# A graph kernel on one Trainium2 core: in the first convolution, 52 of 782 edge tiles come from products with comparison tiles instead of gathers

### Which function is being tuned?

```python
h = x @ W                                   # 6250 x 128 rows
norm = dinv[s] * dinv[d]
msg = h[s] * norm[:, None]                  # one row per edge
out = jax.ops.segment_sum(msg, d, num_segments=num_nodes)
x = gcn_conv(_layernorm(x), W1, b1, src, dst, NUM_NODES)
x = jax.nn.relu(x)
x = gcn_conv(x, W2, b2, src, dst, NUM_NODES)
```

### What was edited?

Of the tiles from 152 on, four in every 52 (152 to 155, 204 to 207, ... 776 to 779: 13 *quads*, 52 tiles) are no longer gathered by POOL in convolution 0. Their rows are selected by products:

- DVE adds `b2` to `xs` in seven pieces in turn 0, SP saves `xs` to HBM (`t_xb`, 6.4 MB), and at group 6 loads the whole table `t_gcn[0]` (3.2 MB) in its place. At turn 8 (`SPLIT`) ACT and DVE split the table into three bf16 parts whose sum is the f32 value (21 casts on ACT, 14 subtractions on DVE, 128x896 each).
- For a quad, the source numbers of its 512 edges are loaded to all partitions and copied to PSUM (`src_place`). For each of the 49 node tiles (a *block*), DVE compares them with the tile's node numbers (128x512, bf16 out, one of six buffers `one_of`), and PE multiplies each of the three parts with it, 3 products of 512 columns, all 147 of a quad adding into one PSUM bank. ACT copies the bank to SBUF, PE turns it upright in four transposes, and ACT writes it into the four ring slots.
- The 637 blocks are spread over turns 9 to 93, seven or eight in each, behind the turn's own products. After the last one, ACT's queue reloads `xs`.
- The gathers come in groups of 8, 8, 8, 8, 8, 8, 4, in both convolutions, with ten semaphores in turn; `fetch` and `freed` follow from that with more small operations. In convolution 0 ACT clears the banks of turn q+1 ahead of its other work in turn q. Convolution 1 gathers all 782 tiles as before.

The diff, cut to its core:

```diff
+OPEN_TURNS = ETP // 8
+RING = 72
+PERIOD = 52
+QUAD = 4
+PARTS_OF = 7
+PLACES = 10
+BUNCHES = [(PERIOD * q + 8 * j, min(8 if j < PARTS_OF - 1 else QUAD, ET - PERIOD * q - 8 * j))
+           for q in range(-(-ET // PERIOD)) for j in range(PARTS_OF) if PERIOD * q + 8 * j < ET]
+WAITS_FROM = next(i for i, (t, n) in enumerate(BUNCHES) if t + n > RING)
+FIRST_QUAD = 2
+QUAD_TILES = [t for t, n in BUNCHES if t % PERIOD == PERIOD - QUAD and n == QUAD][FIRST_QUAD:]
+QUADS = len(QUAD_TILES)
+BLOCKS = QUADS * NT
+HOTS = 6
+SPLIT = 8
...
+        t_xb = nc.dram_tensor("t_xb", (P, NT * D), F32, kind="Internal").ap()
...
+                    for j in range(WAITS_FROM, WAITS_FROM + PARTS_OF):
+                        end = BUNCHES[j][0] + BUNCHES[j][1] - RING
+                        many = len(range(j, len(BUNCHES), PARTS_OF))
+                        v.tensor_copy(freed[:, j:len(BUNCHES):PARTS_OF], krow[:, end:end + PERIOD * (many - 1) + 1:PERIOD]).then_inc(c.sem, c.up())
...
+                    v.tensor_scalar(period, last_of, 1261.0, None, ALU.mult).then_inc(c.sem, c.up())
...
+                    v.tensor_scalar(period, period, 16, None, ALU.arith_shift_right).then_inc(c.sem, c.up())
+                    v.wait_ge(c.sem, c.value())
+                    v.scalar_tensor_tensor(fetch[:], period, -float(PERIOD), last_of, ALU.mult, ALU.add).then_inc(c.sem, c.up())
...
+                    v.tensor_scalar(fetch[:], fetch[:], 3, None, ALU.arith_shift_right).then_inc(c.sem, c.up())
+                    v.wait_ge(c.sem, c.value())
+                    v.scalar_tensor_tensor(fetch[:], period, float(PARTS_OF), fetch[:], ALU.mult, ALU.add).then_inc(c.sem, c.up())
...
+                    helped = conv == 0
+
+                    def by_pool(i):
+                        return not helped or BUNCHES[i][0] not in QUAD_TILES
+
+                    at_place, landed_by = [0] * PLACES, []
+                    for i, (_, many) in enumerate(BUNCHES):
+                        if by_pool(i):
+                            at_place[i % PLACES] += 16 * many
+                        landed_by.append(at_place[i % PLACES])
...
+                    if helped:
+                        HALF = NT * HID
+                        whole = xs_flat[:, 0:HALF]
+                        parts = [big[:, hot_at + 16 * P:hot_at + 16 * P + HALF // 2].bitcast(BF16),
+                                 xs_flat[:, HALF:HALF + HALF // 2].bitcast(BF16), xs_flat[:, HALF + HALF // 2:2 * HALF].bitcast(BF16)]
+                        one_of = [sb(f"one_of{k}", [P, QUAD * P], BF16, cv) for k in range(HOTS)]
...
+                        src_place = ps[5][:, 0:QUAD * P]
...
+                        def quad_place(k):
+                            return ps[4 + 2 * (k % 2)][:, 0:QUAD * P]
+
+                        def turn_of(b):
+                            return SPLIT + 1 + PERIOD // 4 * b // (2 * NT)
+
+                        turn_blocks = {}
+                        for m in range(BLOCKS):
+                            turn_blocks.setdefault(turn_of(m), []).append(m)
+                        uprights = {turn_of(k * NT + NT - 1) + 1: k for k in range(QUADS)}
...
-                        for p in range(HALVES):
-                            if p >= HALF_RING:
-                                g.load([freed_to], freed[0:1, p:p + 1])
+                        for i, (first_tile, many) in enumerate(BUNCHES):
+                            if not by_pool(i):
+                                continue
+                            if i >= WAITS_FROM:
+                                g.load([freed_to], freed[0:1, i:i + 1])
                                 g.reg_alu(freed_at, freed_to, 0, ALU.max)
                                 g.wait_ge(s_used.sem, s_used.base + g.snap(freed_at, min_val=0, max_val=STEPS))
...
+                            for e in range(first_tile, first_tile + many):
+                                g.indirect_dma_start(out=ring[:, e % RING, :], out_offset=None, in_=t_gcn[conv],
+                                                     in_offset=bass.IndirectOffsetOnAxis(ap=idx1[:, e:e + 1], axis=0)
+                                                     ).then_inc(s_row[i % PLACES].sem, 16)
...
+                        if helped:
+                            for g in range(NG):
+                                w = slice(g * GT * D, (g + 1) * GT * D)
+                                sp.wait_ge(s_dve.sem, s_dve.base + 2 + g)
+                                sp.dma_start(t_xb[:, w], xs_flat[:, w]).then_inc(s_saved.sem, 16)
+                        for i in range(len(BUNCHES)):
+                            if helped and i == SPLIT - 2:
+                                sp.wait_ge(s_saved.sem, s_saved.base + 16 * NG)
+                                sp.dma_start(whole.rearrange("p (n f) -> p n f", f=HID), t_gcn[conv].rearrange("(n p) f -> p n f", p=P)).then_inc(s_rows_in.sem, 16)
+                            if by_pool(i):
+                                sp.wait_ge(s_row[i % PLACES].sem, s_row[i % PLACES].base + landed_by[i])
+                            else:
+                                sp.wait_ge(s_helped.sem, s_helped.base + QUAD_TILES.index(BUNCHES[i][0]) + 1)
                             sp.sem_inc(s_c.sem, 1)
...
+                        def clear(q):
                             if q >= 2:
                                 a.wait_ge(s_added.sem, s_added.base + q - 1)
                             a.copy(sums(q), zero_sum[:, 0:1].unsqueeze(2).to_broadcast([P, GROUP, HID])).then_inc(s_clear.sem, 1)
...
+                        def stage(k):
+                            first_tile = QUAD_TILES[k]
...
+                            for h in range(2):
+                                at = first_tile + 2 * h
+                                a.dma_start(src_stage[h], src[at:at + 2, :].rearrange("t e -> (t e)").unsqueeze(0).to_broadcast([P, 2 * P])
+                                            ).then_inc(s_staged.sem, 16)
...
+                        def flatten(k):
+                            a.wait_ge(s_block.sem, s_block.base + (k + 1) * NT)
+                            if k:
...
+                            a.copy(turned_rows[:], quad_place(k)).then_inc(s_flat.sem, 1)
...
+                        def put_back(k):
...
+                            a.wait_ge(s_upright.sem, s_upright.base + k + 1)
+                            if first_tile >= RING:
+                                a.wait_ge(s_used.sem, s_used.base + GROUP * ((first_tile - RING + QUAD + NT - 2) // GROUP + 1))
+                            a.copy(ring[:, at:at + QUAD, :], quad_place(k).rearrange("p (t f) -> p t f", f=HID)).then_inc(s_helped.sem, 1)
...
+                        def split_parts():
+                            a.wait_ge(s_rows_in.sem, s_rows_in.base + 16)
+                            for m in range(3):
...
+                                    if m:
+                                        a.wait_ge(s_less.sem, s_less.base + (m - 1) * NG + g + 1)
+                                    a.copy(parts[m][:, w], whole[:, w]).then_inc(s_part.sem, 1)
+
+                        def scalar_help(q):
+                            if q == SPLIT:
...
+                            if q - 1 in uprights:
+                                put_back(uprights[q - 1])
...
+                                if n == 20 and k + 1 < QUADS:
+                                    stage(k + 1)
+                                if n == 3 and k:
+                                    flatten(k - 1)
+                                if b == BLOCKS - 1:
+                                    flatten(k)
...
+                                        a.dma_start(xs_flat[:, w], t_xb[:, w]).then_inc(s_back.sem, 16)
...
+                        for q in range(2 * TURNS):
+                            if conv == 0 and 2 <= q + 1 < 2 * TURNS:
+                                clear(q + 1)
+                            if conv == 0:
+                                scalar_help(q)
...
+                        def block(b):
+                            k, n = divmod(b, NT)
...
+                                t.wait_ge(s_part.sem, s_part.base + 3 * NG)
+                            if n == 0 and k >= 2:
+                                t.wait_ge(s_helped.sem, s_helped.base + k - 1)
+                            t.wait_ge(s_one_v.sem, s_one_v.base + b + 1)
+                            for m, rows in enumerate(parts):
+                                o = t.matmul(quad_place(k), rows[:, n * HID:(n + 1) * HID], one_of[b % HOTS][:], start=n == 0 and m == 0,
+                                             stop=n == NT - 1 and m == 2, skip_group_check=True)
+                            o.then_inc(s_block.sem, 1)
...
+                        def tensor_help(q):
+                            for b in turn_blocks.get(q, []):
+                                block(b)
+                            if q in uprights:
+                                k = uprights[q]
```

(90 more changed lines are left out.)

56 lines of the change are left out of this document (36 added, 20 removed).

### Where does the old version spend its time?

The page is one execution under the profiler, slowest core; times in us unless marked ns, Lnnn a source line. Parts: engine busy times, 40 slices in busy tenths (PEclk is TensorE's granted clock), DMA queues, the critical chain, the costliest instruction groups (busy, mean ns, idle before and its releaser), DMA issues. The chain is left out here.

```text
span 4341.1 us, 48722 instructions
## 1 busy us (share of the span) xinstructions
PE 2731.0 (63%) x12610; PEld 2187.4 (50%) x12610; DVE 2147.7 (49%) x4371; ACT 1116.2 (26%) x2854; POOL 2600.8 (60%) x2731
## 2 busy tenths in 40 slices
PE   5333433333344444334599899777778777767998
PEld 4333333333344443333488444456666666646776
DVE  7422222222322222222677444378888888874666
ACT  6111111111111111111155222244444444425222
POOL 6677777777677777777533422177777777742000
PEclk9655665566666556655699999878888888875999
DMA  4522222222322221222389554444444444430000
GB/s 125 117 55 53 53 53 53 53 53 58 86 53 53 53 53 53 53 53 53 103 262 303 194 200 179 161 136 139 137 136 141 136 136 141 136 122 23 17 22 21
DMA packets 217305, 437.05 MB, mean 101 GB/s; under 512 B 54179, under 2 KB 128291, under 8 KB 210244
## 3 DMA queue, kind: packets, MB, share of 16 engines
q0 software_dynamic: 102016, 246.46, 20.9%
q1 hardware_dynamic: 84164, 150.77, 9.9%
q10 hardware_dynamic: 30848, 36.54, 2.9%
HBM read 332.04 MB, written 107.31 MB: 101 GB/s over the span
## 5 line engine op out<-in xcount | busy, mean ns | idle before, releaser
L1431 POOL DMA_INDIRECT ring<-t_gcn,idx x1564 | 1480.2, 946 | 499.4 <-issue 476.4
L1505 PE MATMUL psum<-ring,big 128*128 x3328 | 752.6, 418 | 1175.0 <-SPq L1441 1166.7
L1505 PEld LDWEIGHTS psum<-ring,big 128*128 128x128 f32 x3328 | 701.2, 321 | 1218.5 <-issue 1218.5
L1817 POOL DMA_INDIRECT xs_ring<-t_msg,idx x832 | 799.7, 961 | 380.5 <-issue 249.4
L1537 DVE TENSOR_TENSOR big<-big,psum 128x1024 f32 x208 | 254.0, 1221 | 1428.7 <-PE psum L1505 1427.6
L1464 ACT COPY psum<-zero_sum 128x1024 f32<-128x1024 f32 x208 | 211.0, 1015 | 1334.8 <-DVE big L1537 1316.8
L1950 PE MATMUL psum<-xs_ring,a_hot 128*128 128x264 f32 x1456 | 409.9, 442 | 0.0
L1950 PEld LDWEIGHTS psum<-xs_ring,a_hot 128*128 128x128 f32 x1456 | 332.1, 228 | 75.8
L1704 PE MATMUL psum<-big,a_xnt 128*128 128x512 f32 x784 | 354.0, 594 | 0.5 <-ACT a_xnt L1676 0.5
L222 DVE TENSOR_TENSOR big<-dloc,psum 128x1024 f32<-128x1024 f32 x208 | 252.5, 1214 | 4.4 <-PEq L705 4.3
L2083 DVE TENSOR_TENSOR xs_ring<-xs_ring,psum 128x2048 f32<-128x2048 f32 x104 | 235.9, 2269 | 0.9 <-ACT psum L1876 0.9
(11 more groups left out here) (445 smaller groups left out, 4430.6 us busy)
## 6 DMA issues: line engine op xcount, KB each, us to landing
t_msg<-a_rows SPq DMA_DIRECT2D x49, 1056.0 KB
big<-t_w ACTq DMA_DIRECT2D x105, 256.0 KB
a_near<-t_near SPq DMA_DIRECT2D x52, 512.0 KB, 4.2
ring<-t_gcn,idx POOLq DMA_INDIRECT x1564, 2.5
ring<-t_tok SPq DMA_DIRECT2D x105, 128.0 KB, 3.8
t_y<-ring SPq DMA_DIRECT2D x105, 128.0 KB, 3.7
xs_ring<-t_msg,idx POOLq DMA_INDIRECT x832
xs_ring<-in_x SPq DMA_DIRECT2D x7, 896.0 KB, 11.7
```

Source lines behind the costliest of these rows:

```text
L1431: g.indirect_dma_start(out=ring[:, p % HALF_RING * 8 + j, :], out_offset=None, in_=t_gcn[conv], in_offset=bass.IndirectOffsetOnAxis(ap=idx ...
L1505: m = t.matmul(opened[:, bass.ds(to[j], ROW_BYTES)].bitcast(F32), hot[q % 2][:, j, :], ring_bytes[:, bass.ds(at[j], ROW_BYTES)].bitcast(F3 ...
L1817: g.indirect_dma_start(out=ring[:, slot, :, :].rearrange("p h c -> p (h c)"), out_offset=None, in_=t_msg, in_offset=bass.IndirectOffsetOnA ...
```

### How long did it take before?

| | |
|---|---|
| median of 3 runs | 4334.39 us (4334.35 to 4335.98) |
| span of the profiled execution, the only time that it has | 4341.1 us |
| convolution 0, first to last start of a gather | 126.78 to 1104.45 us |
| convolution 1, first to last start of a gather | 1124.39 to 2101.3 us |
| gathers | 782 in each |
| busy in the span | PE 63%, DVE 49%, POOL 60%, ACT 26% |

### Did it help?

Change in run time: -1.2%.

| | before | changed |
|---|---|---|
| median | 4334.99 us (4 runs) | 4281.61 us (4 runs, 4280.05 to 4284.59) |
| ratio | | 0.9878 (0.9864 to 0.9892) |
| profiled execution: its span | 4341.1 us | 4280.3 us (its own time 4282.13) |
| gathers in convolution 0, first and last start | 126.78, 1104.45 us | 126.75, 1042.73 us |
| first gather of convolution 1 | 1124.39 us | 1067.10 us |

The forecast was 4276.4 us with a range from 4268 to 4300; 53.4 us were saved instead of 58.0.

A forecast was written before the change was run, and what follows sets the result against it. POOL's gather issue, 1.25 us each, was taken to bound convolution 0. The terms -60.0 + 1.0 + 1.0 = -58.0 us turned 4334.4 into 4276.4 us, with a range from 4268 to 4300.

The forecast's parts named there:

- What bounds it: Convolution 0 lasts as long as POOL issues gathers, 1.25 us each; POOL waits only for its own issue.
- -60.0: POOL in convolution 0: twelve of 13 quads count, 48 gathers x 1.25 us; the last lies behind tile 775.
- +1.0 for the table chain: Ahead of the first gather, DVE's table chain grows by four small operations: +1.0 us, between 0 and 1.2.
- +1.0 for gathers beside the subtractions, from 0 to 3.9: The split's 14 DVE subtractions slow POOL's gathers: 14 x 0.07 = +1.0 us, at most 14 x 0.28 = 3.9.
- The cover: DVE, PE, SP and ACT keep up beside POOL's 8.79 us turns; PE may lag about nine turns, costing nothing.
- The limit of 0.33 us per product: PE's blocks: the lag decides from a turn of 9.77 us, a product of 0.33 us at the high level.
- Rule against row: PE's weight loads: trace rows show them overlapping products; the skill's rule denies it, making the sum near zero.
- Rival 3: DVE's comparisons slow POOL's gathers by 0.14 us per us of 440 us, +61, about 4337 us; 4 in 100.
- Rival 1: PE becomes the bound at the low clock level, about 0.43 us per product: +334, about 4668 us; 6 in 100.
- Rival 2: PE's loads are not hidden, 0.33 us per product: -6, about 4328 us, no change; 4 in 100.
- Rival 4: Helped quads or the split come late and PE waits; 10 to 35 us lost, 4286 to 4311 us; 4 in 100.
- Markers: Signs of being right, among them convolution 0's last gather starting near 1041 us and convolution 1's first at 1066.

The follow-up runs named there:

- e_drop_only: Changed kernel without the help: 52 gathers dropped, nothing in their place, no save, split, comparisons, blocks or reload; 4277.04 us, ratio 0.9865 to the kernel before.
- e_last_by_pool: Changed kernel with the thirteenth quad (tiles 776 to 779) gathered by POOL again, twelve quads left; 4282.53 us, ratio 0.9878 to the kernel before.
- e_src_sbuf: Changed kernel with a quad's source numbers in SBUF instead of PSUM, so comparisons read and write SBUF alone; 4317.38 us, ratio 0.9956 to the kernel before.

### Why was the prediction right, point by point?

- *What bounds it*: POOL's cadence, before and after. Confirmed by the waits and by e_drop_only.
- *-60.0*: measured 60.1 (e_drop_only). Twelve quads, not thirteen, is confirmed by e_last_by_pool.
- *+1.0 for the table chain*: the chain runs from 120.46 to 125.58 us now, from 121.31 to 125.62 before: +0.8. The first gather itself can't show it: it starts anywhere from 125.1 to 128.4 us in the twelve traces.
- *+1.0 for gathers beside the subtractions, from 0 to 3.9*: this is the term that was wrong. It is 5.2 us by the trace, above my upper end. What was wrong is the unit: I priced it per DVE operation, 0.07 us as the mean and 0.28 as the worst (over twelve operations; the trace has ten with two SBUF inputs). But what is lost is lost per gather, and it is what is left of the operation in which the gather starts, less 0.12 us. The earlier trace rows show this already: the gather of 1074.81 ends at 1076.04, 0.82 us after the operation that ends at 1075.22. There the operations last 1.36 us and start 1.39 us apart, no less densely than in the split, but the second and third gather start only 0.3 us before the end of one, and the loss is small by that phase. In the split seven gathers lose 0.68 to 0.76 us each. With it the sum is -60.0 + 0.8 + 5.2 = -54.0, and 53.4 us were saved. The time lies in the range because its upper end stood 24 us above the forecast, for other reasons too; this term was not bounded rightly.
- *The cover*: a comparison 0.67 to 0.74 us (forecast 0.69), a product 0.217 (0.226), a turn's own products 2.05 (1.99), clock 0.92 to 0.97 of full between 326 and 926 us. The limit of 0.33 us per product, put as three products, is 1 us per block; five products at 1.08 us were past it and four at 0.87 were not.
- *Rule against row*: three products with three different weight tiles follow each other every 0.217 us at the high level, where a load and a product one after the other were put at 0.33, so loads are hidden for bf16 too. The rule of the Trainium skill, page "TensorE: Matmul & The Clock Gate", section "Part 3: Packing small matmuls — row/col tiling", that a load overlaps with running products only when it targets other rows, does not hold in these runs. Its case, 4328 us, did not come.
- *Rival 3* was wrong for the comparisons, since they read PSUM, and right as a mechanism: it came with the subtractions, and with the comparisons as soon as they read SBUF (e_src_sbuf). That it then cost the 0.14 us per us that I had taken for its price is luck: the loss is not proportional to DVE's time. The Trainium skill, page "GPSIMD Engine Reference", section "Specifications", says that POOL shares its SBUF interfaces with VectorE and contends with instructions that have two SBUF inputs or run in a two-port mode. The runs agree for two inputs (1.70 against 0.94 us) and for comparisons between SBUF buffers, which ran at 0.44 us of busy time each instead of 0.68; that this is the two-port mode no run shows.
- *Rivals 1, 2 and 4*: not seen. *Markers*: last gather forecast near 1041, is 1042.73; convolution 1 near 1066, is 1067.10.

### What carries over to other kernels?

When one engine issues at a fixed cadence and all else waits for it, work moved elsewhere pays cadence times count (48 x 1.25 = 60.0, measured 60.1), until the helper is full: count its busy time per turn against the shortened turn, and leave out what lies behind the last thing that is waited for. If POOL's gathers are the bound, let what DVE does beside them read an operand from PSUM, even where SBUF would make the operation faster. Before a contention is priced, look at where in the disturbing operation each disturbed one starts: a mean over a few cases holds for their phase alone, and the bound is the whole length of the operation for each gather.

### What did the runs show of the hardware that was not expected?

- A gather that starts more than 0.13 us before the end of a DVE operation of over 0.7 us with two SBUF inputs ends 0.81 to 0.83 us after that operation: 112 of 112 in twelve traces. It cost 0.76 us each beside subtractions of 1.08 us (1.70 instead of 0.94), 0.15 us beside operations of 1.36 us that the gather met near their end (1.09), and 1.0 us at the worst (1.91 to 1.97, five gathers in four runs). Only the start is held up: the rest of the gather runs beside the next operation. For comparisons between SBUF buffers the pattern is not so regular (84 of the 196 lengthened gathers end 0.81 to 0.83 us after one).
- The same subtractions with one input in PSUM, 1.09 us each, leave the gather at 0.94 to 0.95 us, wherever it starts.
- Executions of the same kernel have one of two cadences of gathers, 1.2483 to 1.2486 or 1.2506 to 1.2508 us apart in convolution 1: 4 us over 1564 gathers. Of the twelve traces three have the longer one. It should be looked at before profiles are subtracted. It is not all: the two profiled executions among the experiments that have it took 10 and 11 us more than the other run, or the median, of their kernel, and the rest stays open.
